# First recurrence: routing, weight splits and early mixing in odd steps

## The chip, the cores and the metric

The kernel runs on one core of a Trainium2 chip. The metric is the device time of one execution in microseconds (us), the median of three runs. All tensors stand in memory laid out for the kernel; the host only changes layouts.

## The reference, cut to what matters

Four layers follow each other on x, 128 sequences of 64 steps with 256 features, each added to its input:

```
x = x + L0(cond, x)        # gated recurrence over 64 steps
x = x + L1(x, ids, cond)   # mixture of 16 experts, rows routed by a hash of ids
x = x + L2(cond, x)        # gated recurrence
x = x + L3(x, cond)        # plain recurrence

L0, per step:  z = sigmoid(x_t W_z + h U_z + v_z);  r = sigmoid(x_t W_r + h U_r + v_r)
               hh = tanh(x_t W + (r * h) U + v_h);  h = (1 - z) * h + z * hh
L1:            dx = xprev - x;  xk = x + dx * time_maa_k;  xr = x + dx * time_maa_r
               e = ids * 5099 % 16;  pos = count of e before this row;  slot = 512 * e + pos if pos < 512
               y[slot] = relu(xk w_key[e])^2 w_value[e];  result = sigmoid(xr w_recept^T) * y
```

What L1 calls slot is known from ids alone: a running count of one-hot rows (`running`), the counts of the partitions before (`count_before`, a matmul), their sum, product, reduction and bounds (`place`). The sigmoid is called the receptance.

## The kernel before

Features lie on the 128 partitions in two halves (k), the 128 sequences along the free axis. A step t of the first recurrence is written by `pair_a`, two steps to a pair n = t // 2; q and s tell the pair's bank and the step in it. Every engine has its own instruction stream, in the order of the code, and waits on semaphores.

In a step TensorE multiplies h with U_r and U_z (`prod32`, L440), does part of the projection of the next pair (`project_x`, by `prod_split`, L461, three passes over a high and a low part), then multiplies rg with U_h, then goes on with the projection. ScalarE makes the sigmoids and the tanh (L848), the high part of x of the pair after next in even steps (`split_x`), and refills banks. VectorE makes rg = r * h (L1272), wh (L1275), the token-shift mix xk of the step before (`mix`, L1159), hh (L1284), the new h (L1289), the transpose of xk into quad (`turn`, L1166), in even steps the low part of x (`low_x`), and last what `spare(t)` gives it. GpSimd adds h to xs (L1538), makes dx (L1541), and scatters finished rows of xk to their slots with an indirect DMA (L1550). SyncE stores quad in four parts to `turned` (L372), loads a row back turned (`load_row`, L361) into a ring of four, and loads x. A row's place in the ring is free when its scatter has landed.

`sent_by(t)` is the number of rows scattered by step t: none until step SLOTS, then two a step until it has caught up, then one. `spare` is the list of extra work of VectorE: `running` in steps 0 and 1, `place` in steps 3 to 6, `low_matrix` (the low part of three weights for later layers) in steps 49 to 51, `early_xr` in steps 52 to 59: for pair n the difference of neighbours (L1204) and two mixing halves (L1210). EARLY = 10 pairs have their receptance computed around the end of the recurrence: `early_high` on ScalarE, `early_low` on VectorE, `early_rec` on TensorE. Pairs 8 and 9 of `early_xr` come behind the last step; their tiles are the ones of pairs 0 and 1. Behind that SyncE loads the first expert's rows (`load_rows`, L344, when all scatters have landed), TensorE turns them (`turn_first`, L574), and the experts begin.

VectorE's stream has pairs 0 to 3 and 24 to 31 written out and the others in a loop; ScalarE's has 0 to 5 and 24 to 31.

Of the kernel before, what the change touches and what calls it, by code (L numbers as in the profile page):

```python
# [40 lines left out]
B, T, D = 128, 64, 256  # L41
K = D // P
W = K * B
NP = T // 2
E, F = 16, 512
# [12 lines left out]
HELD = 4  # L58
EARLY = 10
RA = 15  # L60
SLOTS = 6
LAG = 3
TURN = T - 3
Q = P // 4
# [13 lines left out]
def build(nc, x, cond, ids, cmats, mats, smats, vecs, w_key, w_value, out, turned, rows, yrows):  # L78
    with ExitStack() as ctx:
# [28 lines left out]
        dx2 = [sb("dx2", [P, 2 * W])]  # L108
        xr = [sb("xr", [P, 2 * W])]
# [8 lines left out]
        with ExitStack() as phase:  # L118
# [5 lines left out]
            onehot = sb("onehot", [P, E, T])  # L124
# [96 lines left out]
        dx2_ready, xr_ready, xr_hi, xr_lo = sem("dx2_ready"), sem("xr_ready"), sem("xr_hi"), sem("xr_lo")  # L221
# [68 lines left out]
        def xr_slot(n):  # L290

            if n < 6:
                return wsrc[:, n, :, :].rearrange("p k d -> p (k d)")
            return (xr[0], dx2[0])[n - 6][:, :] if n < 8 else xr_slot(n - 8)

        def xrs_of(n):

# [22 lines left out]
        def _(sp):  # L320
# [43 lines left out]
            for t in range(TURN + 1):  # L364
                if t < TURN:
                    sp.wait_ge(quad_ready, t + 1)
                while loaded < t and (loaded < 4 or scatter_step(loaded - 4) <= t):
                    load_row(loaded)
                    loaded += 1
                if t < TURN:  # L370
                    for i in range(4):
                        sp.dma_start(turned[t * B:(t + 1) * B, i * 2 * Q:(i + 1) * 2 * Q].rearrange("(j b) c -> b j c", b=Q),  # L372
                                     quad[i * Q:(i + 1) * Q, t % 4, :].rearrange("b (j c) -> b j c", j=4))\
                          .then_inc(hop[t % 4], 16)
                n = FIRST + t
                if n < NP:
                    sp.wait_ge(x_in, loads_of(n) - 16)
                    sp.dma_start(xs[:, pair(n)], x[:, n * 2 * W:(n + 1) * 2 * W]).then_inc(x_in, 16)
                if n == NP:
                    sp.dma_start(wsrc[:, 3:6, :, :], smats[:, 3:6, :, :]).then_inc(wrest_in, 16)  # L380
                if n == NP + 1:
                    sp.dma_start(wm[:, L2_H:L3_H + 1, :, :], mats[:, L2_H:L3_H + 1, :, :]).then_inc(wrest_in, 16)
                if n in (NP + 2, NP + 4):
                    load_kv((n - NP - 2) // 2, (n - NP - 2) // 2)
# [43 lines left out]
        def _(pe):  # L428
# [82 lines left out]
            def pair_a(n, q):  # L511
                xn = split_of(xsp[:, 1 - q, :, :, :, :])
                for s in range(2):
                    t = 2 * n + s
                    more = exists(n + 1)
                    if isinstance(t, int) and t == 0:
                        continue
                    start = isinstance(t, int) and t == 1
                    for g, (m, done) in enumerate(((U_R, r_mm), (U_Z, z_mm), (U_H, c_mm))):
                        if s == 0 and isinstance(n, int) and n == 1:  # L520
                            pe.wait_ge(cond_in[g], 1)
                        if g == 2 and start:
                            pe.wait_ge(x_lo, 2)
                            project_x(0, 1, 1, xn).then_inc(proj_mm[0], 1)
                        elif g == 2:
                            if isinstance(t, int) and t == 2:
                                count_before()

                            if isinstance(n, int) and n == NP - 1:
                                early_rec(2 * s)  # L530
                            if more and s == 0:
                                pe.wait_ge(x_lo, n + 2)
                                project_x(0, n + 1, 1 - q, xn, 0, 4)
                            if more and s == 1:
                                project_x(1, n + 1, 1 - q, xn, 6, 10)
                        rhs = (lambda k: rg[:, k, :]) if g == 2 else (lambda k: h[:, s, half(k)])
                        prod32(step_of(gates[g][q], s), wm[:, m, :, :], rhs,
                               ready=(rh_ready, 2 * t - 2) if g == 2 else (h_ready, 2 * t)).then_inc(done, 1)

                    if more and s == 0:  # L540
                        project_x(0, n + 1, 1 - q, xn, 4).then_inc(proj_mm[0], 1)
                        project_x(1, n + 1, 1 - q, xn, 0, 6)
                    if more and s == 1:
                        project_x(1, n + 1, 1 - q, xn, 0 if start else 10).then_inc(proj_mm[1], 1)
                        project_x(2, n + 1, 1 - q, xn).then_inc(proj_mm[2], 1)
                    if isinstance(t, int) and t > TURN:
                        turn_rows(t - 1)
                    if isinstance(n, int) and n == NP - 1:
                        early_rec(1 + 2 * s)
# [180 lines left out]
        def _(act):  # L730
# [15 lines left out]
            def split_matrix(m):  # L746
                act.activation(wr_of(m)[:, m % 3, HI, :, :], wsrc[:, m, :, :], ACT.Copy).then_inc(ws_hi, 1)
# [60 lines left out]

            def spare(t):

                if t == T - 15:
                    act.wait_ge(wrest_in, 32)
                if T - 15 <= t < T - 12:
                    split_matrix(3 + t - (T - 15))
                if t == T - 5:
                    act.wait_ge(slots_ready, 1)
                    act.wait_ge(zfill, 16 * (ZPARTS + 1))
                    high_key(0, 0, 0)
                if t == T - 4:
                    early_high(0)  # L820
                if t == T - 3:
                    early_high(1)
                    high_value(0, 0, 0)
                if t == T - 2:
                    early_high(2)
                    early_sig(0)
                    early_high(3)
# [59 lines left out]
                act.wait_ge(vec_in, 16)  # L887
                seed_first(g)

            for n in range(6):  # L890
                pair_a(n, n % 2, n // 2)
            with act.Fori(3, NP // 2 - 4) as i:
                pair_a(2 * i, 0, i)
                pair_a(2 * i + 1, 1, i)
            for n in range(NP - 8, NP):
# [161 lines left out]
        def _(dve):  # L1057
# [66 lines left out]
            def low_matrix(m):  # L1124
                dve.wait_ge(ws_hi, m + 1 if m > 2 else ORDER.index(m) + 1)
                low(wr_of(m)[:, m % 3, LO, :, :], wsrc[:, m, :, :], wr_of(m)[:, m % 3, HI, :, :], ws_lo)
# [70 lines left out]
                f = [xrs[p][:, c, :, :, :].rearrange("p s k b -> p (s k b)") for c in (HI, LO)]  # L1197
                low(f[LO], xr[src][:, :], f[HI], xr_lo)

            def early_xr(n):  # L1200

                if n >= 8:
                    dve.wait_ge(xr_lo, n - 7)
                dve.tensor_tensor(xr_slot(n), xs[:, pair(n, before=1)], xs[:, pair(n)], ALU.subtract)\  # L1204
                   .then_inc(dx2_ready, 1)
                dve.wait_ge(dx2_ready, n + 1)
                xr3 = xr_slot(n).rearrange("p (s k b) -> p s k b", s=2, k=K)
                x3 = xs[:, pair(n)].rearrange("p (s k b) -> p s k b", s=2, k=K)
                for k in range(K):
                    a = dve.scalar_tensor_tensor(xr3[:, :, k, :], xr3[:, :, k, :], vec[:, V_MR, k:k + 1],  # L1210
                                                 x3[:, :, k, :], ALU.mult, ALU.add)
                a.then_inc(xr_ready, 1)
# [7 lines left out]
            def spare(t):  # L1220

                if t < 2:
                    running(t)
                if 3 <= t < 7:
                    place(t - 3)
                if T - 15 <= t < T - 12:
                    low_matrix(3 + t - (T - 15))
                if T - 12 <= t < T - 4:
                    early_xr(t - (T - 12))
                if t == T - 4:  # L1230
                    early_low(0)
                if t == T - 3:
                    early_low(1)
                    low_key(0, 0)
                if t == T - 2:
                    dve.tensor_scalar(stay[:, :], vec[:, V_MK, :], -1.0, 1.0, ALU.mult, ALU.add).then_inc(stay_ready, 1)
                    early_low(2)
                    early_low(3)
# [60 lines left out]
                    if isinstance(t, int):  # L1299
                        spare(t)  # L1300

            for n in range(4):
                pair_a(n, n % 2, n // 2)
            with dve.Fori(2, NP // 2 - 4) as i:
                pair_a(2 * i, 0, i)
                pair_a(2 * i + 1, 1, i)
            for n in range(NP - 8, NP):
                pair_a(n, n % 2, n // 2)

            t = T - 1  # L1310
# [6 lines left out]
            a.then_inc(xk_ready, 1)  # L1317
            dve.tensor_tensor(xs[:, at(t)], xs[:, at(t)], h[:, 0, :], ALU.add).then_inc(x1_ready, 1)
            early_low(5)
            early_xr(8)  # L1320
            early_low(6)
            early_xr(9)
            early_low(7)
            low_value(0, 0)
            early_low(8)
# [160 lines left out]
            n = EARLY + 3  # L1486
# [174 lines left out]
```

## Time and profile before

| | |
|---|---|
| median of three runs | 804.24 us (802.52 to 806.35) |
| profiled execution, device time | 805.41 us |
| span of the profile | 803.7 us |
| busy: TensorE, VectorE, ScalarE, GpSimd | 771.5, 628.9, 466.4, 280.0 us |
| chain that ended last: TensorE | 50% of the span |
| mean granted clock of TensorE | 0.997 |

The first recurrence takes roughly from 16 to 338 us. In the tables of rows below, a timeline has the start and the busy time in us, the engine, the line, the operation, the output and inputs by the program's names, and in brackets the idle time of the engine before it and what ended it. An engine called "SPq" is SyncE's queue, issuing DMAs.

### The profile page before, as it was taken

Reading aid. Unit: us, or ns where it says so; the run is one execution under the profiler, and the core shown is the slowest. Engines: PE = TensorE matmul, PEld = TensorE weight load, DVE = VectorE, ACT = ScalarE, POOL = GpSimd, SP = SyncE. Lnnn points to the kernel's source line nnn. Section 1 sums busy time; section 2 is a strip of 40 time slices with the busy share of each in tenths; the row PEclk is TensorE's granted clock in tenths of the full one; section 3 lists DMA queues with packets and bytes.
Section 4 is the critical chain, followed back from the end, with each engine's and each line's share of the span. In section 5 each row is a group of like instructions: output and inputs, shape, how many; then the busy total and the mean of one; then the engine's idle time right before and its main releaser. Section 6 shows DMA issues by size and latency. Waiting matters only on the chain.

```text
span 803.7 us, 18845 instructions
## 1 busy us (share of the span) xinstructions
PE 771.5 (96%) x6182; PEld 742.9 (92%) x6182; DVE 628.9 (78%) x1439; ACT 466.4 (58%) x1070; POOL 280.0 (35%) x296
## 2 busy tenths in 40 slices
PE   8999999999999988988999999997999999999996
PEld 8989999999999878977888898896999999999996
DVE  5877667676667888978888888867988889777772
ACT  5344444444444434656777777754667676666674
POOL 3337555555555545600000000006343434344411
PEclk9999999999999999999999999999999999999998
DMA  9956555663333222246786778513354544455543
GB/s 335 309 142 167 143 138 133 159 212 78 85 82 82 73 69 61 77 131 173 169 209 181 166 176 209 131 53 92 70 111 86 105 91 91 107 119 117 117 79 66
DMA packets 119052, 104.38 MB, mean 130 GB/s; under 512 B 72674, under 2 KB 97769, under 8 KB 118882
## 3 DMA queue, kind: packets, MB, share of 16 engines
q1 hardware_dynamic: 107826, 78.19, 36.2%
q0 software_dynamic: 10608, 24.77, 14.9%
q10 hardware_dynamic: 576, 0.92, 0.3%
q8 instruction: 19, 0.31, 0.2%
q14 instruction: 23, 0.19, 0.1%
HBM read 54.30 MB, written 49.68 MB: 129 GB/s over the span
## 4 chain that ended last, share of the span: by engine, by line
PE 50%; DVE 4%; ACT 1%; issue 1%; DMA 1%; ACTq 0%; DVEq 0%; POOLq 0%
PE bank L461 14%; PE bank L440 14%; PE bank L597 11%; PE bank L585 9%; PE bank L628 2%; DVE wvr L1122 0%; DVE hsq L1362 0%; DMA yrow<-yrows,slot_i 0%; DVE hidr L1122 0%; ACT hidr L920 0%; DVE wkr L1122 0%; DMA yrows<-yo 0%; DVE bank L1347 0%; DVE dx L1192 0%; DVE xsp L1122 0%
## 5 line engine op out<-in xcount | busy, mean ns | idle before, releaser
L440 PE MATMUL bank<-h,wm 128*128 128x128 f32 x2032 | 248.6, 275 | 0.8 <-ACT h L1000 0.8
L440 PEld LDWEIGHTS bank<-h,wm 128*128 128x128 f32 x2032 | 237.5, 192 | 1.4 <-ACT h L1000 1.0
L461 PE MATMUL bank<-xsp,wr_g 128*128 128x256 f32 x1152 | 165.9, 288 | 0.0
L1587 POOL DMA_INDIRECT yrow<-yrows,slot_i x64 | 71.8, 1122 | 224.3 <-DMA yrows<-yo 201.1
L461 PEld LDWEIGHTS bank<-xsp,wr_g 128*128 128x128 f32 x1152 | 143.9, 189 | 0.0
L597 PEld LDWEIGHTS bank<-wvr,hidr 128*128 128x128 f32 x768 | 93.0, 191 | 7.2 <-issue 7.1
L597 PE MATMUL bank<-wvr,hidr 128*128 128x256 f32 x768 | 95.4, 284 | 3.4 <-DVE hidr L1122 3.4
L1538 POOL TENSOR_TENSOR xs<-xs,h 128x256 f32<-128x256 f32 x63 | 46.4, 736 | 144.2 <-DVE h L1289 133.9
L585 PE MATMUL bank<-einr,wkr 128*128 128x512 f32 x384 | 93.4, 396 | 1.7 <-DVE einr L1122 1.2
L585 PEld LDWEIGHTS bank<-einr,wkr 128*128 128x128 f32 x384 | 70.0, 188 | 20.3 <-ACT hrel L929 5.1
L848 ACT ACTIVATE rg<-bank 128x256 f32<-128x256 f32 x63 | 24.2, 384 | 109.7 <-PE bank L440 109.7
L440 PE MATMUL bank<-rg,wm 128*128 128x128 f32 x504 | 67.8, 277 | 9.5 <-DVE rg L1272 9.3
L1596 POOL DMA_DIRECT2D out<-h x31 | 30.2, 974 | 129.4 <-ACT h L1000 117.2
L440 PEld LDWEIGHTS bank<-rg,wm 128*128 128x128 f32 x504 | 61.4, 191 | 12.2 <-DVE rg L1272 12.1
L1550 POOL DMA_INDIRECT rows<-ein,slot_i x64 | 67.5, 1055 | 12.3 <-issue 10.6
L1428 DVE TENSOR_TENSOR gz<-g,xs 128x128 f32<-128x128 f32 x128 | 34.1, 290 | 37.6 <-ACT g L988 37.0
L1272 DVE TENSOR_TENSOR rg<-rg,h 128x128 f32<-128x128 f32 x126 | 37.5, 337 | 32.3 <-ACT rg L848 32.1
L1541 POOL TENSOR_TENSOR dx<-xs 128x256 f32<-128x256 f32 x63 | 60.1, 954 | 4.9
L920 ACT ACTIVATE hidr<-hsq 128x512 fp32r<-128x512 f32 x64 | 40.2, 628 | 25.0 <-DVE hsq L1362 24.8
L461 PE MATMUL bank<-x2s,wr 128*128 128x256 f32 x372 | 51.6, 287 | 1.1 <-DVE x2s L1122 1.1
L832 ACT ACTIVATE bank<-v 128x512 f32<-128x512 f32 x90 | 51.5, 598 | 0.9
L461 PE MATMUL bank<-x3s,wr 128*128 128x256 f32 x372 | 51.5, 287 | 0.1
(137 smaller groups left out, 1248.4 us busy)
## 6 DMA issues: line engine op xcount, KB each, us to landing
rows<-zeros SPq DMA_DIRECT2D x4, 2048.0 KB
wkv<-w_key SPq DMA_DIRECT2D x16, 512.0 KB, 4.6
wkv<-w_value SPq DMA_DIRECT2D x16, 512.0 KB, 6.0
out<-xs SPq DMA_DIRECT2D x31, 256.0 KB, 3.1
out<-h POOLq DMA_DIRECT2D x31, 256.0 KB, 4.3
turned<-quad SPq DMA_DIRECT2D x244, 32.0 KB
ein<-turned SPq DMA_DIRECT2D x61, 128.0 KB, 2.0
ein<-rows SPq DMA_DIRECT2D x60, 128.0 KB, 5.7
```

What stands on the lines that cost most here:

```text
L440: mm = pe.matmul(dst(o), w[:, k, o * P:(o + 1) * P], rhs(k), start=start and o == 0 and k == 0, stop=k == K - 1, skip_group_check=True)
L461: mm = pe.matmul(pair_of(bk)[:, o, :, :], wr_of(m)[:, m % 3, a, k, o * P:(o + 1) * P], rhs(b, k), start=not seeds and (o, k, a, b) == (0, ...
L585: mm = pe.matmul(HB[f % 2][:, :], wkr[:, u, a, k, f * P:(f + 1) * P], einr[:, b, k, :], start=k == 0 and (a, b) == (HI, HI), stop=k == K - ...
L597: mm = pe.matmul(OB[2 * u + s // 2][:, (s % 2) * D:(s % 2 + 1) * D], hidr[:, a, f, s * P:(s + 1) * P], wvr[:, u, b, f, :], start=f == 0 an ...
L832: act.activation(gates[g][q][:, :], v2[:, g, :, :, :].rearrange("p k s b -> p (k s b)"), ACT.Copy)\
L920: act.activation(hidr[:, HI, f, :], hsq[:, f % 2, :], ACT.Copy).then_inc(hid_hi, 1)
L1272: dve.tensor_tensor(rg[:, k, :], rg[:, k, :], hp[:, half(k)], ALU.mult).then_inc(rh_ready, 1)
L1428: dve.tensor_tensor(gz[:, half(k)], g2[:, half(k)], xs[:, bass.ds(t * W + W + k * B, B)], ALU.mult)\
L1538: pool.tensor_tensor(xs[:, at(t)], xs[:, at(t)], h[:, 1 - u, :], ALU.add).then_inc(x1_ready, 1)
L1541: pool.tensor_tensor(dx[:, u, :], xs[:, at(t - 1)], xs[:, at(t)], ALU.subtract).then_inc(dx_ready, 1)
L1550: pool.indirect_dma_start(rows, bass.IndirectOffsetOnAxis(slot_i[:, t:t + 1], axis=0), row[:, u, :], None, bounds_check=last_slot, oob_is_ ...
L1587: pool.indirect_dma_start(yrow[:, u, :], None, yrows, bass.IndirectOffsetOnAxis(slot_i[:, t:t + 1], axis=0), bounds_check=zero_row, oob_is ...
```

## The change

`place` goes from steps 3, 4, 5, 6 to steps 5, 7, 9, 11, and `count_before`, the matmul before it, from step 2 to step 3. SLOTS goes from 6 to 11, so that scatters begin in step 12. The loads of the weights that `low_matrix` splits go from SyncE's steps 26 and 27 to 6 and 8; VectorE's splits go to steps 13, 15, 17 and ScalarE's to 12, 14, 16. `early_xr` is cut in two: `early_delta`, and two steps later `early_mix`, for all ten pairs in odd steps from 19 to 57. Pairs 8 and 9 get tiles of their own in `onehot`, which nothing reads any more behind `place`. VectorE's loop over pairs is written out in full, ScalarE's up to pair 9.

```diff
--- before.py
+++ after.py
@@ -58,7 +58,10 @@
 HELD = 4
 EARLY = 10
 RA = 15
-SLOTS = 6
+SLOTS = 11
+PLACE = 5
+SPLIT = 13
+MIX = 19
 LAG = 3
 TURN = T - 3
 Q = P // 4
@@ -291,7 +294,9 @@
 
             if n < 6:
                 return wsrc[:, n, :, :].rearrange("p k d -> p (k d)")
-            return (xr[0], dx2[0])[n - 6][:, :] if n < 8 else xr_slot(n - 8)
+            if n < 8:
+                return (xr[0], dx2[0])[n - 6][:, :]
+            return onehot[:, (n - 8) * E // 2:(n - 7) * E // 2, :].rearrange("p e t -> p (e t)")
 
         def xrs_of(n):
 
@@ -376,9 +381,9 @@
                 if n < NP:
                     sp.wait_ge(x_in, loads_of(n) - 16)
                     sp.dma_start(xs[:, pair(n)], x[:, n * 2 * W:(n + 1) * 2 * W]).then_inc(x_in, 16)
-                if n == NP:
+                if t == 6:
                     sp.dma_start(wsrc[:, 3:6, :, :], smats[:, 3:6, :, :]).then_inc(wrest_in, 16)
-                if n == NP + 1:
+                if t == 8:
                     sp.dma_start(wm[:, L2_H:L3_H + 1, :, :], mats[:, L2_H:L3_H + 1, :, :]).then_inc(wrest_in, 16)
                 if n in (NP + 2, NP + 4):
                     load_kv((n - NP - 2) // 2, (n - NP - 2) // 2)
@@ -523,7 +528,7 @@
                             pe.wait_ge(x_lo, 2)
                             project_x(0, 1, 1, xn).then_inc(proj_mm[0], 1)
                         elif g == 2:
-                            if isinstance(t, int) and t == 2:
+                            if isinstance(t, int) and t == 3:
                                 count_before()
 
                             if isinstance(n, int) and n == NP - 1:
@@ -808,10 +813,10 @@
 
             def spare(t):
 
-                if t == T - 15:
+                if t == SPLIT - 1:
                     act.wait_ge(wrest_in, 32)
-                if T - 15 <= t < T - 12:
-                    split_matrix(3 + t - (T - 15))
+                if t in (SPLIT - 1, SPLIT + 1, SPLIT + 3):
+                    split_matrix(3 + (t - SPLIT + 1) // 2)
                 if t == T - 5:
                     act.wait_ge(slots_ready, 1)
                     act.wait_ge(zfill, 16 * (ZPARTS + 1))
@@ -887,9 +892,9 @@
                 act.wait_ge(vec_in, 16)
                 seed_first(g)
 
-            for n in range(6):
+            for n in range(10):
                 pair_a(n, n % 2, n // 2)
-            with act.Fori(3, NP // 2 - 4) as i:
+            with act.Fori(5, NP // 2 - 4) as i:
                 pair_a(2 * i, 0, i)
                 pair_a(2 * i + 1, 1, i)
             for n in range(NP - 8, NP):
@@ -1197,12 +1202,13 @@
                 f = [xrs[p][:, c, :, :, :].rearrange("p s k b -> p (s k b)") for c in (HI, LO)]
                 low(f[LO], xr[src][:, :], f[HI], xr_lo)
 
-            def early_xr(n):
-
-                if n >= 8:
-                    dve.wait_ge(xr_lo, n - 7)
+            def early_delta(n):
+
                 dve.tensor_tensor(xr_slot(n), xs[:, pair(n, before=1)], xs[:, pair(n)], ALU.subtract)\
                    .then_inc(dx2_ready, 1)
+
+            def early_mix(n):
+
                 dve.wait_ge(dx2_ready, n + 1)
                 xr3 = xr_slot(n).rearrange("p (s k b) -> p s k b", s=2, k=K)
                 x3 = xs[:, pair(n)].rearrange("p (s k b) -> p s k b", s=2, k=K)
@@ -1221,12 +1227,14 @@
 
                 if t < 2:
                     running(t)
-                if 3 <= t < 7:
-                    place(t - 3)
-                if T - 15 <= t < T - 12:
-                    low_matrix(3 + t - (T - 15))
-                if T - 12 <= t < T - 4:
-                    early_xr(t - (T - 12))
+                if PLACE <= t < PLACE + 8 and (t - PLACE) % 2 == 0:
+                    place((t - PLACE) // 2)
+                if t in (SPLIT, SPLIT + 2, SPLIT + 4):
+                    low_matrix(3 + (t - SPLIT) // 2)
+                if MIX <= t < MIX + 4 * EARLY and (t - MIX) % 4 == 0:
+                    early_delta((t - MIX) // 4)
+                if MIX <= t < MIX + 4 * EARLY and (t - MIX) % 4 == 2:
+                    early_mix((t - MIX) // 4)
                 if t == T - 4:
                     early_low(0)
                 if t == T - 3:
@@ -1299,12 +1307,7 @@
                     if isinstance(t, int):
                         spare(t)
 
-            for n in range(4):
-                pair_a(n, n % 2, n // 2)
-            with dve.Fori(2, NP // 2 - 4) as i:
-                pair_a(2 * i, 0, i)
-                pair_a(2 * i + 1, 1, i)
-            for n in range(NP - 8, NP):
+            for n in range(NP):
                 pair_a(n, n % 2, n // 2)
 
             t = T - 1
@@ -1317,9 +1320,7 @@
             a.then_inc(xk_ready, 1)
             dve.tensor_tensor(xs[:, at(t)], xs[:, at(t)], h[:, 0, :], ALU.add).then_inc(x1_ready, 1)
             early_low(5)
-            early_xr(8)
             early_low(6)
-            early_xr(9)
             early_low(7)
             low_value(0, 0)
             early_low(8)
```

## Rows read from the trace of the kernel before

**Rows 1.** waits in the first recurrence: who, releaser; total us, times, longest.

```profile
ACT rg L848 <- PE bank L440: 109.7, 63, 2.3
...
PE bank L440 <- DVE rg L1272: 9.3, 12, 1.3
...
PE bank L461 <- DVE xsp L1122: 0.6, 2, 0.4
...
PE bank L461 <- DVE xrs L1122: 0.5, 1, 0.5
```

**Rows 2.** timeline, VectorE, undisturbed steps: start, busy (us), line, op, idle before.

```profile
59.98 0.49 DVE L1289 TENSOR_TENSOR h<-hh,wh 128x128 f32<-128x128 f32 x2
...
64.78 0.49 DVE L1289 TENSOR_TENSOR h<-hh,wh 128x128 f32<-128x128 f32 x2
...
66.88 0.49 DVE L1272 TENSOR_TENSOR rg<-rg,h 128x128 f32<-128x128 f32 x2 [1.25 <-ACT rg L848]
```

**Rows 3.** timeline of VectorE while slots are worked out (steps 3 to 5).

```profile
32.82 0.49 DVE L1289 TENSOR_TENSOR h<-hh,wh 128x128 f32<-128x128 f32 x2
...
35.23 0.91 DVE L1272 TENSOR_TENSOR rg<-rg,h 128x128 f32<-128x128 f32 x2
...
39.89 1.75 DVE L1108 TENSOR_TENSOR count<-count,onehot 128x1024 f32<-128x1024 f32 x1
...
44.92 1.91 DVE L1110 TENSOR_REDUCE pos<-count 128x64 f32<-128x1024 f32 x1
```

**Rows 4.** timeline of VectorE from the first of the later splits to step 60.

```profile
256.92 0.49 DVE L1289 TENSOR_TENSOR h<-hh,wh 128x128 f32<-128x128 f32 x2
...
257.69 1.08 DVE L1122 TENSOR_TENSOR wr<-wsrc,wr 128x512 fp32r<-128x512 f32 x1
...
261.72 0.49 DVE L1289 TENSOR_TENSOR h<-hh,wh 128x128 f32<-128x128 f32 x2
...
271.86 0.49 DVE L1289 TENSOR_TENSOR h<-hh,wh 128x128 f32<-128x128 f32 x2
...
275.69 0.48 DVE L1272 TENSOR_TENSOR rg<-rg,h 128x128 f32<-128x128 f32 x2
...
278.16 0.49 DVE L1289 TENSOR_TENSOR h<-hh,wh 128x128 f32<-128x128 f32 x2
...
319.27 0.49 DVE L1289 TENSOR_TENSOR h<-hh,wh 128x128 f32<-128x128 f32 x2
```

**Rows 5.** one line's instructions: count, ns least/median/most, first and last start.

```profile
L1204 DVE TENSOR_TENSOR wsrc<-xs x8: 680/1088/1212, 273.6 to 340.3; 128x512 f32<-128x512 f32 x8
...
L1210 DVE SCALAR_TENSOR_TENSOR wsrc<-wsrc,vec,xs x16: 472/484/837, 274.9 to 341.4; 128x256 f32<-128x256 f32 x16
```

**Rows 6.** GpSimd: all of line L1541; its timeline with two scatters a step.

```profile
L1541 POOL TENSOR_TENSOR dx<-xs x63: 725/1056/1598, 16.4 to 331.8; 128x256 f32<-128x256 f32 x63
...
65.37 0.72 POOL L1538 TENSOR_TENSOR xs<-xs,h 128x256 f32<-128x256 f32 x1 [0.44 <-DVE h L1289]
```

**Rows 7.** timeline of VectorE and TensorE in step 2.

```profile
24.99 0.48 DVE L1272 TENSOR_TENSOR rg<-rg,h 128x128 f32<-128x128 f32 x2
...
25.22 0.37 PE L492 MATMUL bank<-total,lower 128*128 128x16 f32 x2 [1.06 <-DVE total L1096]
...
25.99 1.05 PE L440 MATMUL bank<-rg,wm 128*128 128x128 f32 x8
```

**Rows 8.** timeline of SyncE's queue, the longest step with two row loads.

```profile
65.66 2.41 SPq L361 DMA_DIRECT2D ein<-turned  x2
...
68.11 2.14 SPq L372 DMA_DIRECT2D turned<-quad  x4
```

**Rows 9.** TensorE and SyncE between recurrence and experts; the load's size, us to landing.

```profile
347.24 1.04 PE L574 MATMUL bank<-ident,ein 128*128 128x128 f32 x8
...
341.83 0.40 SPq L344 DMA_DIRECT2D ein<-rows  x1
...
ein<-rows SPq DMA_DIRECT2D x1, 512.0 KB, 4.1
```

## The prediction

> **What bounds the kernel now.** I read the page's span first, then the table of waits over the first recurrence, then VectorE's and TensorE's timelines there, and last the stretch between the recurrence and the experts. The waits are short: TensorE's matmuls with U stand idle for rg (the reset gate times h, made by VectorE) 12 times, 9.3 us in all, and a few more microseconds go to the weight splits xsp and xrs of the early receptances [rows 1]. The timelines say in which steps. I call the start of the op that writes the new h (L1289) the beat of a step. In undisturbed steps it comes every 4.80 us, and rg starts 2.10 us after it, after a gap of 1.25 us in which VectorE waits for ScalarE [rows 2]. From the beat at 59.98 to that at 256.92 there are 41 steps of 4.803 us: nothing is lost there [rows 2, 4]. Two stretches are slower. From 32.82 to 59.98 are five steps in 27.16 us, 3.15 us over five undisturbed ones; these carry the four parts of `place` in steps 3 to 6 [rows 2, 3]. From 256.92 to 319.27 are eleven steps in 62.35 us, 9.52 us over; these carry three `low_matrix` and eight `early_xr` [rows 4]. So the reader is to see TensorE nearly full, with 12.67 us lost exactly where VectorE has extra work at the end of a step.
>
> **The rule that prices a piece.** After beat 271.86 VectorE did the regular split of x (even steps have one) and a whole `early_xr`; rg came 3.83 us after the beat and the next beat 6.30 us after it, 1.50 us late [rows 4]. So a beat is late by the start of rg less 2.33 us; from the undisturbed 2.10 there are 0.23 us of cover. A piece in an odd step, which has no split of x, starts 0.77 us after the beat (the `low_matrix` at 257.69), so it has about 1.5 us.
>
> **The change part by part.**
>
> *Removed.* The 9.52 us of steps 49 to 59 and the 3.15 us of steps 3 to 6 go, and the work comes back as smaller pieces in odd steps.
>
> *Weight splits at steps 13, 15, 17.* The one at 257.69 was already in an odd step: 1.08 us, and the beats around it are 4.80 us apart [rows 4]. Three times nothing. ScalarE's half of each split goes to the even step before, behind its tanh; there ScalarE waited for TensorE ahead of the next reset gate, 1.7 us in the mean (109.7 over 63) [rows 1], so this too costs nothing; without that cover it would cost about what VectorE's op of that size takes alone, 0.7 us [rows 5].
>
> *Ten deltas at steps 19, 23 to 55.* The same shape as that split. Their durations run from 680 to 1212 ns [rows 5]; the long ones came behind the split of x. In the odd step I take 1.08 us, which ends 1.85 us after the beat, ahead of the 2.10 us at which ScalarE frees rg. Nothing.
>
> *Ten mixes at steps 21, 25 to 57.* A mix is two halves of 484 ns (472 to 837) [rows 5]; no row shows one directly behind the transpose. Alone they end 1.65 us after the beat: nothing. But GpSimd works at the same time: its sum into xs starts 0.59 us after the beat and takes 0.72 us, and its dx follows, 0.73 us alone but 1.06 us in the median [rows 6]. The row of the `low_matrix` shows what meeting does: 1.08 us in place of 0.68, the 0.40 that the sum still had to run. So the first half ends at 0.77 + 0.40 + 0.48 = 1.65; by then dx (due at 1.39) is pending, and if it goes first the second half waits to about 2.1 and ends at 2.59, with rg at 2.5: 0.18 us late. The upper end is 0.5 us, what the `place` part with a long op and a delayed rg pays (below). Between 0 and 0.5 I take 0.18, as the sum with dx in between is nearest to what these rows show of two neighbours in turn: ten mixes, 1.8 us (0 to 5).
> The Trainium skill has a rule for this (page "SBUF — State Buffer", section "Who interferes with whom"): a VectorE instruction with two SBUF inputs and a GpSimd instruction that reads SBUF use one read interface in turn, each holding it for its whole length. By it dx would part the two halves each time and the ten cost these 1.8 us; by the longest row of a half alone, 837 ns, rg would come in time and they would cost nothing. The trace agrees with the rule as far as 1.08 against 0.68 us goes; no row shows the parted mix.
>
> *The four parts of `place`, now in steps 5, 7, 9, 11.* The first was in an odd step already: rg started 2.41 us after the beat at 32.82 and took 0.91 in place of 0.49 us [rows 2, 3], in effect 2.83: 0.50 late, unchanged. The second (1.75 us in an even step [rows 3], some 0.5 of it waiting for dx) waits 0.40 for the sum and runs about 1.2, to 2.4; dx is then due and holds rg up as in the first: 0.5. The third, 1.91 us with one input [rows 3], was in an odd step too: 0.77 + 1.95 = 2.72, so 0.39. The fourth is five short linked ops; I bound it by 0 and the first's 0.50 and take 0.50. Sum 1.9 us (0.9, if the two moved ones fit, to 2.5) in place of 3.15: 1.25 gained.
>
> *`count_before` from step 2 to 3.* TensorE's queue stood 1.06 us for the totals, then ran four projection matmuls, and U began at 25.99, though rg was done at 25.47 [rows 7]. In step 3 the totals are long there. I gain 0.52 us and pay the two small matmuls, at most the 0.37 us of their row [rows 7] and less where they overlap, in a step that has no idle time: 0.3 (0 to 0.5).
>
> *Two `early_xr` leave the stretch behind the recurrence.* Each is 0.68 + 0.88 us there [rows 5], 3.1 in all on VectorE, ahead of splits that TensorE waits for: 0.6 and 0.5 us [rows 1]. Those waits go, since ScalarE's halves are done earlier. What is late next is the load of the first expert's rows: issued at 341.83, landing in 4.1 us, at 345.9; TensorE's first use is at 347.24 [rows 9]. So at most 1.3 us; I take 1.1 (0.5 to 1.3).
>
> *Scatters, five steps later.* GpSimd sends two rows a step from step 12 to step 20 in place of steps 7 to 10, then one a step as before, so the last scatter stays. In such a step its queue still waited 0.44 us for h [rows 6], so sum and dx are in time. Behind a waiting scatter stands the next sum and dx, for which VectorE's xk waits, and that stands ahead of hh and h. SyncE loads two rows per step in steps 12 to 18, and each load waits for an earlier scatter; behind it in the queue stand the four stores of quad and a load of x. The longest such step ran from 65.66 to 70.25 for loads and stores [rows 8], 4.6 us plus 0.4 for the issue of x (as the issue at 341.83 [rows 9]); of the loads' 2.4 us 1.6 are a wait, for a row stored only just before; in the new order the rows are old by then. Nothing, with the cover that the quads are four deep. The two weight loads moved to steps 6 and 8 add two issues to SyncE's queue and pass no wait; ScalarE needs them in step 12.
>
> *Loops written out on ScalarE and VectorE.* The steps in the loop and those written out have the same 4.80 us: nothing.
>
> **The sum.** 9.52 - 1.8 + 1.25 + 0.3 + 1.1 = 10.4 us. The profiled execution took 805.41 us (span 803.7), 1.2 above the median of 804.24; 805.4 - 10.4 = 795.0, and from the median 793.8.
>
> **The rivals.**
> (a) *The mixes are free as well*: the halves go through ahead of dx. For it: dx is due only 0.1 us or so before the first half lets go. Then 1.8 more, and with `place` at its low end 2.8 more: 791.
> (b) *The odd step has no room*: every piece pays what the first `place` pays. 27 pieces (4, 3, 10 and 10) at 0.5 are 13.5 us against 12.67 removed; with 1.4 gained at the ends, 803.6, no change. Against it speaks the `low_matrix` at no cost.
> (c) *Slower, by the scatters*: in steps 12 to 18 SyncE waits for two scatters each time, as long as it did once at 65.66. Two such waits make 2 x 0.4 + 2 x 1.6 + 2.1 + 0.4 = 6.5 us a step, 1.7 over the beat; once the four quads and four rows are used up GpSimd, dx and h follow: seven steps, 12 us, so 806, and above 808 if each wait is 1.8 us. It decides as soon as SyncE's queue needs over 4.80 us in a step for longer than four steps. Against it: GpSimd never waited for a row in the four steps that did the same.
>
> **How the numbers follow.** Forecast 0.62, (a) 0.27, (b) 0.06, (c) 0.05, of which 0.04 over the bound. Differences of under 0.5% (4 us) I count as no change, about what can be told apart. So faster 0.90, same 0.06, slower 0.04. With the bounds of all terms the gain lies between 5.5 and 14; with the spread of the three times (802.5 to 806.4) beside it I give 789.8 to 798.5.
>
> **What would show it.** Beats 4.80 us apart from step 12 to step 59, except 4.98 behind each mix; a mix of some 1.8 us with dx between its halves; the four `place` steps 0.4 to 0.5 us over; no wait of TensorE for the splits behind the recurrence, and the turn of the first expert's rows held by its load. It is wrong if the deltas or splits in odd steps cost time, if xk waits for dx in steps 12 to 20, or if the experts start no earlier against the last beat.

## The result, and the profile after

In four runs of each, side by side, the changed kernel took 793.71 us (791.77 to 796.54) and the kernel before 805.17 us (802.52 to 806.35): ratio 0.9851, 95% interval 0.9821 to 0.9881. The profiled execution took 793.52 us, span 791.8 us. The forecast was 793.8.

The page of the changed kernel: span, busy time of the engines, and the group of matmuls that need rg, with its idle time at the right.

```profile
span 791.8 us, 18600 instructions
...
PE 770.0 (97%) x6182; PEld 743.4 (94%) x6182; DVE 639.8 (81%) x1439; ACT 466.0 (59%) x1070; POOL 285.4 (36%) x296
...
L445 PE MATMUL bank<-rg,wm 128*128 128x128 f32 x504 | 67.4, 277 | 1.5 <-DVE rg L1280 1.4
```

TensorE's work is the same as before, in a shorter span; VectorE is even busy for 11 us longer (639.8 against 628.9): its ops meet GpSimd's more often, as the run with a small dx below shows, in which it is busy for 626.8 us. The waits of the first recurrence, to be read beside [rows 1] (engine, line, releaser; total us, times, longest):

```profile
ACT rg L853 <- PE bank L445: 109.8, 63, 2.3
...
DVE rg L1280 <- ACT rg L853: 12.7, 45, 1.2
...
PE bank L445 <- DVE rg L1280: 1.4, 4, 0.7
...
PE bank L466 <- DVE xsp L1127: 0.2, 1, 0.2
```

TensorE's wait for rg fell from 9.3 us in 12 places to 1.4 us in 4. VectorE's beats show where (timeline of VectorE, as in [rows 2 to 4]; the writing of h is now L1297): the whole stretch with `place` (steps 5 to 11), the first of its parts, a weight split, a mix, and the end of step 60.

```profile
36.53 0.49 DVE L1297 TENSOR_TENSOR h<-hh,wh 128x128 f32<-128x128 f32 x2
...
42.28 1.44 DVE L1110 TENSOR_TENSOR count<-count,before 128x1024 f32<-128x1024 f32 x1
43.76 0.91 DVE L1280 TENSOR_TENSOR rg<-rg,h 128x128 f32<-128x128 f32 x2
...
76.84 0.50 DVE L1297 TENSOR_TENSOR h<-hh,wh 128x128 f32<-128x128 f32 x2
...
81.64 0.49 DVE L1297 TENSOR_TENSOR h<-hh,wh 128x128 f32<-128x128 f32 x2
...
82.42 1.09 DVE L1127 TENSOR_TENSOR wr<-wsrc,wr 128x512 fp32r<-128x512 f32 x1
...
86.45 0.50 DVE L1297 TENSOR_TENSOR h<-hh,wh 128x128 f32<-128x128 f32 x2
...
120.07 0.49 DVE L1297 TENSOR_TENSOR h<-hh,wh 128x128 f32<-128x128 f32 x2
...
120.84 1.68 DVE L1216 SCALAR_TENSOR_TENSOR wsrc<-wsrc,vec,xs 128x256 f32<-128x256 f32 x2
122.44 0.48 DVE L1280 TENSOR_TENSOR rg<-rg,h 128x128 f32<-128x128 f32 x2
...
124.91 0.49 DVE L1297 TENSOR_TENSOR h<-hh,wh 128x128 f32<-128x128 f32 x2
...
307.73 0.49 DVE L1297 TENSOR_TENSOR h<-hh,wh 128x128 f32<-128x128 f32 x2
```

From 36.53 to 76.84 are eight steps in 40.31 us, 1.9 us over eight of 4.803. A split in an odd step costs nothing (81.64 to 86.45). A mix makes the next beat come after 4.84 us (120.07 to 124.91). From 76.84 to 307.73 are 48 steps in 230.89 us, 0.35 over. The two late beats of steps 62 and 63 (1.1 and 1.5 us) are as they were; the work that stands there was not moved.

Two smaller places, TensorE's timeline: in step 2 it waits for rg and no longer for the totals, and behind the recurrence the first expert's rows are turned when their load lands.

```profile
24.66 1.16 PE L445 MATMUL bank<-rg,wm 128*128 128x128 f32 x8 [0.70 <-DVE rg L1280]
...
334.43 1.09 PE L579 MATMUL bank<-ident,ein 128*128 128x128 f32 x8 [0.34 <-DMA ein<-rows]
```

The last beat before it starts at 324.71, so the turn comes 9.7 us after it; before it was 347.24 [rows 9] less 336.25, 11.0 us.

### The profile page after: what moved, and what is told of

Read it like the earlier page. It is cut to its first block, busy times and chain, and to the rows that moved or that the text cites. A ratio compares the mean times of both kernels' runs of the same rounds, so it can differ in the third digit from the quotient of the medians.

```text
span 791.8 us, 18600 instructions
## 1 busy us (share of the span) xinstructions
PE 770.0 (97%) x6182; PEld 743.4 (94%) x6182; DVE 639.8 (81%) x1439; ACT 466.0 (59%) x1070; POOL 285.4 (36%) x296
## 4 chain that ended last, share of the span: by engine, by line
PE 88%; DVE 6%; DMA 2%; ACT 2%; issue 1%; POOL 0%; ACTq 0%; DVEq 0%; POOLq 0%; SPq 0%
PE bank L445 35%; PE bank L466 30%; PE bank L602 11%; PE bank L590 10%; PE bank L633 2%; DMA wc<-cmats 1%; DMA ein<-rows 1%; ACT bank L837 1%; DMA yrow<-yrows,slot_i 0%; DVE hsq L1363 0%; DMA rows<-ein,slot_i 0%; DVE wkr L1127 0%; DVE rg L1280 0%; DVE wvr L1127 0%; DMA yrows<-yo 0%
## 5 line engine op out<-in xcount | busy, mean ns | idle before, releaser
L1588 POOL DMA_INDIRECT yrow<-yrows,slot_i x64 | 73.8, 1154 | 224.3 <-DMA yrows<-yo 200.7
L1551 POOL DMA_INDIRECT rows<-ein,slot_i x64 | 67.0, 1046 | 13.0 <-issue 11.5
L1542 POOL TENSOR_TENSOR dx<-xs 128x256 f32<-128x256 f32 x63 | 63.9, 1015 | 4.9
L993 ACT ACTIVATE g<-bank,vec 128x128 f32<-128x128 f32 x128 | 40.1, 364 | 20.4 <-PE bank L445 19.4
L1280 DVE TENSOR_TENSOR rg<-rg,h 128x128 f32<-128x128 f32 x126 | 41.5, 368 | 12.9 <-ACT rg L853 12.7
```

What stands on the lines that cost most here:

```text
L993: act.activation(g2[:, half(k)], pair_of(banks[q])[:, k, s, :], ACT.Sigmoid, bias=vec[:, V_B2, k:k + 1]).then_inc(g_sig, 1)
L1280: dve.tensor_tensor(rg[:, k, :], rg[:, k, :], hp[:, half(k)], ALU.mult).then_inc(rh_ready, 1)
L1542: pool.tensor_tensor(dx[:, u, :], xs[:, at(t - 1)], xs[:, at(t)], ALU.subtract).then_inc(dx_ready, 1)
L1551: pool.indirect_dma_start(rows, bass.IndirectOffsetOnAxis(slot_i[:, t:t + 1], axis=0), row[:, u, :], None, bounds_check=last_slot, oob_is_ ...
L1588: pool.indirect_dma_start(yrow[:, u, :], None, yrows, bass.IndirectOffsetOnAxis(slot_i[:, t:t + 1], axis=0), bounds_check=zero_row, oob_is ...
```

## The experiments

Theory A is the prediction's: a beat is late by the start of rg (from the beat before) less 2.33 us, plus what rg itself takes over its usual 0.49 us, and nothing else of the change counts. The rivals are named with each run. "Late" means over 4.803 us; beats are read from each run's own profile, as they are not touched by what happens later. Runs came in three sets with their own runs of the kernel before (805.78, 806.24 and 804.36 us).

**Whole pieces in ten odd steps.**

```diff
-                if MIX <= t < MIX + 4 * EARLY and (t - MIX) % 4 == 0:
-                    early_delta((t - MIX) // 4)
                 if MIX <= t < MIX + 4 * EARLY and (t - MIX) % 4 == 2:
+                    early_delta((t - MIX) // 4)
                     early_mix((t - MIX) // 4)
```

> The changed kernel, but the delta and the mix of a pair stand in one odd step, ten such steps in place of twenty. Theory A (a beat is late by the start of rg less 2.33 us): rg comes about 3.04 us after the beat, as behind such a whole piece in the kernel before, so each of ten beats is 0.7 us late in place of 0.04: 7.1 - 0.4 = 6.7 us longer than the changed kernel, about 800.4 us. Theory B (the gain comes from having the work spread early over the recurrence, from the loops written out and from the later scatters, not from the size of a piece): no difference to the changed kernel, 793.7 us.

799.73 us, ratio 0.9939 (0.992 to 0.9958). Ten beats are 0.70 to 0.71 us late, all others as in the changed kernel: 6.7 us longer, as A says. VectorE's timeline at the first of them:

```profile
119.41 0.50 DVE L1296 TENSOR_TENSOR h<-hh,wh 128x128 f32<-128x128 f32 x2
...
120.18 1.08 DVE L1207 TENSOR_TENSOR wsrc<-xs 128x512 f32<-128x512 f32 x1
121.30 1.23 DVE L1216 SCALAR_TENSOR_TENSOR wsrc<-wsrc,vec,xs 128x256 f32<-128x256 f32 x2
122.45 0.48 DVE L1279 TENSOR_TENSOR rg<-rg,h 128x128 f32<-128x128 f32 x2
...
124.92 0.49 DVE L1296 TENSOR_TENSOR h<-hh,wh 128x128 f32<-128x128 f32 x2
```

rg starts 3.04 us after the beat; 3.04 - 2.33 = 0.71. So cutting the pieces is worth 6.7 us: work spread just as early, in whole pieces, does not have them.

**The routing back in steps 3 to 6, scatters late.**

```diff
-                if PLACE <= t < PLACE + 8 and (t - PLACE) % 2 == 0:
-                    place((t - PLACE) // 2)
+                if 3 <= t < 7:
+                    place(t - 3)
...
-                            if isinstance(t, int) and t == 3:
+                            if isinstance(t, int) and t == 2:
                                 count_before()
```

> The changed kernel, but the four parts of place stand in steps 3 to 6 again and count_before in step 2; scatters still begin in step 12. Theory A: the beats of steps 4 to 7 are late by 3.15 us in all in place of 1.9, and the beats of steps 2 and 3 together by 0.4 us more: 1.65 us longer, about 795.4 us. Theory B (later slots and scatters are what pays): no difference to the changed kernel.

795.12 us, ratio 0.9873 (0.9842 to 0.9903). The beats of steps 4 to 7 are 0.51, 1.23, 0.40 and 1.04 us late, those of the kernel before to 0.02 us; steps 2 and 3 together take 0.41 us more than in the changed kernel. 1.7 us by the beats: A.

**Late scatters alone, in the kernel before.**

```diff
-SLOTS = 6
+SLOTS = 11
```

> The kernel before, with scatters beginning in step 12 in place of step 7 and nothing else changed. Theory A: the scatters are off the path, no difference to the kernel before, 805 us, beats 4.80 us apart from step 8 to 49. Theory B (the scatters beside place cost part of the 12 us): some microseconds shorter. Rival c of the prediction (rows come too late with two scatters a step for nine steps): up to 12 us longer, with xk waiting for dx.

805.78 us, ratio 1.0008 (0.9993 to 1.0023). The steps between beats are those of the kernel before to 0.03 us. The scatters neither pay nor cost, which also goes against rival (c).

**Loops written out, in the kernel before.**

```diff
-            for n in range(4):
-                pair_a(n, n % 2, n // 2)
-            with dve.Fori(2, NP // 2 - 4) as i:
-                pair_a(2 * i, 0, i)
-                pair_a(2 * i + 1, 1, i)
-            for n in range(NP - 8, NP):
+            for n in range(NP):
                 pair_a(n, n % 2, n // 2)
```

(and ScalarE's up to pair 9.)

> The kernel before, with VectorE's loop over pairs written out in full and ScalarE's up to pair 9, nothing else changed. Theory A: no difference to the kernel before, 805 us, since steps in the loop and steps written out had the same 4.80 us. Theory B (the loop's register work or fetching its code cost time): several microseconds shorter, with undisturbed beats under 4.80 us.

806.48 us, ratio 1.0008 (0.9992 to 1.0024), undisturbed beats 4.80 us: no gain, to 0.2%.

**Two pairs behind the recurrence again.**

```diff
-                if MIX <= t < MIX + 4 * EARLY and (t - MIX) % 4 == 0:
+                if MIX <= t < MIX + 4 * 8 and (t - MIX) % 4 == 0:
...
             early_low(5)
+            early_delta(8)
+            early_mix(8)
             early_low(6)
+            early_delta(9)
+            early_mix(9)
             early_low(7)
```

(The condition of `early_mix` is cut to eight pairs alike.)

> The changed kernel, but deltas and mixes of pairs 8 and 9 stand behind the recurrence again, in the order of the kernel before. Theory A: two mixes less in odd steps save 0.1 us; TensorE waits again for the splits of the last receptances, and the turn of the first expert's rows comes 11.0 us after the last beat in place of 9.7: 1.2 us longer in all, about 794.9 us. Theory B (the load of the first expert's rows sets that stretch whatever VectorE does): no difference.

793.96 us, ratio 0.9847 (0.9832 to 0.9863): the time alone can't tell it from the changed kernel. TensorE's timeline does:

```profile
326.16 1.63 PE L466 MATMUL bank<-xsp,wr 128*128 128x256 f32 x12 [0.17 <-DVE xsp L1127]
328.30 1.68 PE L466 MATMUL bank<-xrs,wr 128*128 128x256 f32 x12 [0.51 <-DVE xrs L1127]
330.42 3.42 PE L466 MATMUL bank<-xsp,wr 128*128 128x256 f32 x24 [0.44 <-DVE xsp L1127]
...
335.10 1.03 PE L579 MATMUL bank<-ident,ein 128*128 128x128 f32 x8
```

The waits of 0.51 and 0.44 us are back (the one of 0.17 stands in the changed kernel too, at 326.75), and the turn comes 10.98 us after the last beat (324.12), without a wait for the load: 1.26 us later than in the changed kernel.

**GpSimd's dx cut to 8 columns.**

```diff
-                pool.tensor_tensor(dx[:, u, :], xs[:, at(t - 1)], xs[:, at(t)], ALU.subtract).then_inc(dx_ready, 1)
+                pool.tensor_tensor(dx[:, u, 0:8], xs[:, bass.ds(t * W, 8)], xs[:, bass.ds(t * W + W, 8)], ALU.subtract).then_inc(dx_ready, 1)
```

(dx is set to zero once, at the start.)

> The changed kernel, but GpSimd's dx computes only 8 of its 256 columns in each step (the rest of dx stays zero, so xk leaves out most of the token shift). Theory A with GpSimd's dx holding VectorE's two-input ops up: the two halves of a mix run without dx between them, some 1.3 us in place of 1.68, and their beats are 4.80 us apart; the first two parts of place cost under 0.1 us each in place of 0.5; the fourth under 0.2; the third, with one input, still 0.4. About 1.6 us shorter than the changed kernel. Rival (a mix is long by itself behind the transpose, dx has no part in it): mixes stay at 1.68 us, place at 0.5 us each, no difference.

790.44 us, ratio 0.9802 (0.9786 to 0.9817). The parts of `place` cost 0.09, 0.08, 0.39 and nothing; no beat behind a mix is late. VectorE's timeline at the first part of `place`, where rg takes 0.49 us again in place of 0.91, and at the first mix:

```profile
41.79 0.49 DVE L1299 TENSOR_TENSOR h<-hh,wh 128x128 f32<-128x128 f32 x2
...
44.20 0.49 DVE L1282 TENSOR_TENSOR rg<-rg,h 128x128 f32<-128x128 f32 x2
...
46.68 0.49 DVE L1299 TENSOR_TENSOR h<-hh,wh 128x128 f32<-128x128 f32 x2
...
119.97 1.21 DVE L1218 SCALAR_TENSOR_TENSOR wsrc<-wsrc,vec,xs 128x256 f32<-128x256 f32 x2
121.29 0.53 DVE L1282 TENSOR_TENSOR rg<-rg,h 128x128 f32<-128x128 f32 x2
```

1.21 us in place of 1.68, so dx does hold the mix up, and the first, second and fourth parts of `place`. The third part, a reduction with one input, costs the same with and without dx. But it is not only ops with two inputs that are held: in the fourth part it is an op with one tensor input, here with the small dx and then in the changed kernel:

```profile
72.55 0.24 DVE L1120 TENSOR_SCALAR slot_f<-ef 128x64 f32<-128x64 f32 x1
...
72.94 0.77 DVE L1118 TENSOR_SCALAR slot_f<-ef 128x64 f32<-128x64 f32 x1
```

From the first beat to the turn of the first expert's rows it took 312.7 us in place of 314.6, 1.9 us shorter where 1.6 were expected. The time fell by more, 3.3 us (793.71 to 790.44). Most of the rest lies behind the turn, where the profile took 456.2 us in place of 457.4; the mean clock was 0.997 in each of these runs (see the last section).

**Even steps.**

```diff
-MIX = 19
+MIX = 20
```

> The changed kernel, but the ten deltas and ten mixes stand one step later, in even steps, behind the split of x. Theory A: a delta ends with rg at about 2.9 us after the beat, 0.57 late, as the weight split in an even step of the kernel before; a mix about the same; twenty beats at 0.6 in place of ten at 0.04: about 11.5 us longer, 805 us, all of the gain gone. Theory B (small pieces pay whatever step they stand in): no difference to the changed kernel.

806.19 us, ratio 0.9999 (0.9988 to 1.001): the whole gain is gone. Beats behind a delta are 0.57 to 0.58 us late and those behind a mix 0.70 to 0.71; between the first two one more beat is 0.13 us late, with no piece ahead of it. VectorE's timeline at the first delta:

```profile
115.73 0.49 DVE L1297 TENSOR_TENSOR h<-hh,wh 128x128 f32<-128x128 f32 x2
...
117.50 1.21 DVE L1207 TENSOR_TENSOR wsrc<-xs 128x512 f32<-128x512 f32 x1
118.64 0.48 DVE L1280 TENSOR_TENSOR rg<-rg,h 128x128 f32<-128x128 f32 x2
...
121.10 0.49 DVE L1297 TENSOR_TENSOR h<-hh,wh 128x128 f32<-128x128 f32 x2
```

rg starts 2.91 us after the beat; 2.91 - 2.33 = 0.58. That makes 12.4 us by the beats more than the changed kernel, where 11.5 were expected.

**Halved parts of `place`, and once more beside the changed kernel.**

```diff
-SLOTS = 11
-PLACE = 5
-SPLIT = 13
-MIX = 19
+SLOTS = 17
+PLACE = 3
+SPLIT = 19
+MIX = 25
...
-                    link(dve.tensor_tensor(count3, count3, onehot[:, :, :], ALU.mult))
+                    link(dve.tensor_tensor(count3[:, es, :], count3[:, es, :], onehot[:, es, :], ALU.mult))
...
             early_low(7)
-            low_value(0, 0)
+            early_delta(9)
+            early_mix(9)
             early_low(8)
             early_low(9)
+            low_value(0, 0)
```

(es is half of the experts; the sum is halved alike, the reduction by steps, the last part by its ops. Nine pairs in place of ten stand in odd steps, and ScalarE's stream is written out up to pair 11.)

> The changed kernel, with each of the four parts of place cut in two halves for odd steps 3 to 17, slots known in step 17, weight splits in steps 19 to 23, nine deltas and mixes from step 25 on, the tenth pair behind the recurrence, ahead of the last two splits, and the value weights' split behind those. Theory A: each half ends before rg is due, so the 1.9 us of place go to under 0.3; the stretch behind the recurrence stays as it is, as one pair's 1.6 us have room there: 1.6 us shorter than the changed kernel, about 792.1. Rival (each extra piece has a price of its own, some 0.3 to 0.5 us): no shorter or up to 2 us longer.

> The changed kernel once more, on the same chip and beside the same runs of the kernel before as the kernel with halved parts. Theory A: its beats are the same as in its first profile (1.9 us lost to place, 0.04 behind each mix); what differs from run to run lies behind the recurrence, where the granted clock falls once or twice for some microseconds, 1.7 us each time. So 792 to 796 us, and the time from the turn of the first expert's rows to the end is some 455.7 us with no fall seen and up to 459 with two.

> The kernel with halved parts of place once more, beside the changed kernel. Theory A: its first expert's rows are turned 1.6 us earlier after the first beat than in the changed kernel, whatever the clock does later; medians 1.6 us apart if the clock falls as often in both, at the edge of what five rounds can tell. Rival: the two are the same by the beats too.

First 792.57 us, ratio 0.9824 (0.9808 to 0.9839). In the shared set 793.17 us, ratio 0.9844 (0.9821 to 0.9868), beside 793.71 us, ratio 0.986 (0.984 to 0.9881), for the changed kernel: the times don't separate the two. The beats do: none of the eight halves is late, but two single beats (13 and 31) are 0.13 us late in both profiles. They have no piece ahead of them. In the first profile rg starts there some 0.45 us after ScalarE's sigmoid ends, elsewhere 0.14 us after it, and so it is at the odd beat of the run with even steps; the cause stays open. VectorE's timeline of one half and the rg behind it:

```profile
51.15 0.49 DVE L1302 TENSOR_TENSOR h<-hh,wh 128x128 f32<-128x128 f32 x2
...
51.93 1.07 DVE L1117 TENSOR_TENSOR count<-count,onehot 128x512 f32<-128x512 f32 x1
53.28 0.66 DVE L1285 TENSOR_TENSOR rg<-rg,h 128x128 f32<-128x128 f32 x2 [0.28 <-ACT rg L853]
...
55.95 0.49 DVE L1302 TENSOR_TENSOR h<-hh,wh 128x128 f32<-128x128 f32 x2
```

From the first beat to the turn of the first expert's rows it took 313.0 and 313.1 us, the changed kernel 314.6 in both of its profiles: 1.5 us shorter. One pair behind the recurrence, placed there, costs nothing (9.7 and 9.8 us from last beat to turn).

## Why the prediction was right

Compared term by term, by the beats of the two profiles:

| term | predicted us | measured us |
|---|---|---|
| deltas and weight splits in odd steps | 0 | 0 |
| ten mixes | 1.8 | 0.4 |
| four parts of `place` | 1.9 | 1.9 (0.51, 0.51, 0.40, 0.49) |
| `count_before` | 0.3 gained | 0.4 gained |
| handover to the experts | 1.1 gained | 1.27 gained |
| scatters, loops | 0 | 0 |

By these terms the gain is 12.1 us, where the sum had 10.4. By the medians it is 11.5 us (805.17 less 793.71). That 793.8 and 793.71 us lie so close is luck: the gain came out 1.1 us larger than forecast, and the kernel before 0.9 us slower than the 804.24 us from which the forecast was taken.

**The rule of 2.33 us** held for every moved piece in every run: for the whole piece in an odd step, for the even steps and for `place`. In the first two parts of `place` it needs the length of rg with it, as the prediction had it: rg starts 2.42 us after the beat and takes 0.91 us in place of 0.49 (41.34 to 43.76), in effect 2.84. The price of the fourth part was the upper end of a bound and no working; that it was met (0.49 us) is luck, though dx is behind it too, since it vanishes with dx cut.

**The mixes** are the one term of the wrong size, 0.4 us in place of 1.8, nearer to the nothing of rival (a). The mechanism was the forecast's and not the rival's: dx stands between the halves, and without it a mix takes 1.21 us. But rg starts 2.37 us after the beat (120.07 to 122.44), not 2.51. GpSimd's timeline of that step, and ahead of it dx beside the first part of `place`:

```profile
42.72 1.60 POOL L1542 TENSOR_TENSOR dx<-xs 128x256 f32<-128x256 f32 x1
...
120.65 0.73 POOL L1539 TENSOR_TENSOR xs<-xs,h 128x256 f32<-128x256 f32 x1 [0.45 <-DVE h L1297]
121.45 0.79 POOL L1542 TENSOR_TENSOR dx<-xs 128x256 f32<-128x256 f32 x1
```

dx took 0.79 us, hardly more than its least of 0.725 [rows 6], and ran from 1.38 to 2.17 us after the beat. The prediction let the second half begin when dx ends, at about 2.1 (1.39 + 0.73), and end at 2.59. It ended at 2.45 (120.84 + 1.68), so with the 0.48 us of a half alone it was under way by 1.97, 0.20 us ahead of dx's recorded end. The step that failed is thus the wait, taken at the whole recorded length of dx. The other rows say the same: dx beside the first part of `place` took 0.87 us over 0.73, so by this count it was under way at 43.59, 0.13 us ahead of the recorded end of the count (42.28 + 1.44). The prediction's own row had it too: by its figures the sum still had 0.54 us to run when the `low_matrix` began (0.59 + 0.72 - 0.77), and 0.40 was added; it read these as one. With 0.23 us of cover, 0.14 us in a duration is 0.04 or 0.18 us in the step, ten times over: a term near its threshold can't be sized better than its durations. Here the rule of the Trainium skill (page "SBUF — State Buffer", section "Who interferes with whom") holds as far as dx and a half take turns; that each holds the interface for the whole of its recorded length does not fit these overlaps of 0.13 to 0.20 us.

**The handover** went as said, its limit included: TensorE waits for the load (0.34 us), so a further gain in VectorE's work there is worth nothing. That TensorE waited for the splits because of the two pairs was shown by putting them back. (By [rows 1] the waits for the splits were 1.1 us, not a few.)

**The scatters.** SyncE did wait in the steps with two row loads, as rival (c) has it (SyncE's queue from 60 to 125 us; total us, times, longest), and the steps with the longest issuing, of which this is one, look like that of [rows 8]:

```profile
SPq L73 <- DMA rows<-ein,slot_i: 11.8, 11, 2.8
...
87.33 2.19 SPq L366 DMA_DIRECT2D ein<-turned  x2
89.56 1.87 SPq L377 DMA_DIRECT2D turned<-quad  x4
91.48 0.43 SPq L383 DMA_DIRECT2D xs<-x  x1
```

From 87.33 to 91.91 are 4.6 us, under the beat, and VectorE's beats there are 4.80 us apart, so no backlog builds up. The rival had 3.2 us of waits in each of seven steps; the 11.8 us are 1.7 a step. So it failed at the point it had named. A queue that holds over a beat's work was not tried.

**What the sum left out.** The gains of the recurrence and handover add up to 12.1 us (9.17 + 1.25 + 0.41 + 1.27, the first being 9.52 less 0.35), and the span is 11.9 us shorter. Two things that were not forecast nearly cancel. The first beat came 0.67 us earlier (20.52 before, 19.85 after), ahead of all work that was moved. Over the twelve profiles it lies between 19.12 and 20.52 us, at 19.85 and 20.17 in the two of the changed kernel; the two latest, 20.48 and 20.52, are the two with the loops kept, which is too few to say whether writing them out has a part in it. And from the turn to the end of the span it took 457.4 us in place of 456.5; the last section shows with what that goes.

## What to carry to other kernels

In a recurrence bound by one engine, measure from its beat how late a helper's result may come. Here that one number (2.33 us), with the length of the result's own op, priced every piece of side work put into a step, and the thirteen deltas and splits that stayed below it cost nothing. Put side work where the step is empty and cut it below that number, and where two engines take turns at memory count the other one's op with the piece. When the times scatter by more than the effect, read the beats of a stage that the scatter doesn't reach.

## What the runs showed of the hardware

The runs of one kernel differ by 4 us, and the profiles show where most of it lies: in the granted clock of TensorE behind the recurrence (the first beat, 19.12 to 20.52 us over all profiles, adds to it). Stages of the first profile with halved parts (columns: stretch, its length, busy time of each engine, granted clock, share of DMA, GB/s):

```profile
356.00:364.00 8.00, 7.82 (x51) 7.76 (x52) 6.96 (x11) 4.29 (x8) 0.00 (x0) 0.79 0.31 45
364.00:528.00 164.00, 163.33 (x1032) 143.99 (x1031) 137.16 (x194) 117.89 (x197) 0.00 (x0) 1.00 0.65 163
528.00:536.00 8.00, 6.11 (x39) 5.93 (x40) 5.37 (x14) 2.46 (x4) 6.25 (x6) 0.79 0.23 67
536.00:560.00 24.00, 20.47 (x173) 19.63 (x172) 20.03 (x48) 12.86 (x35) 9.51 (x9) 1.00 0.25 77
```

The same places in the kernel before with late scatters:

```profile
347.26:380.00 32.74, 27.98 (x170) 23.98 (x169) 28.57 (x42) 22.04 (x36) 0.00 (x0) 1.00 0.55 142
380.00:530.00 150.00, 150.00 (x941) 131.98 (x940) 128.77 (x181) 108.36 (x181) 0.00 (x0) 1.00 0.69 172
530.00:560.00 30.00, 24.17 (x197) 23.13 (x196) 22.99 (x50) 14.24 (x29) 12.92 (x12) 1.00 0.23 71
```

Twice the clock lies at 0.79 over 8 us, between its levels of 1.2 and 2.4 GHz; 0.21 x 8 is 1.7 us of work not done at the full level. Both times TensorE had just waited several times, in the first expert and between the experts and the next layer. The waits are the same where the clock doesn't fall: in the first expert 3.0, 1.1 and 0.5 us with the fall, and 3.0, 1.2 and 0.5 us in the run with late scatters. So what decides on a fall stays open. In every profile with falls they lie at the first of these places or at both. From the turn of the first expert's rows to the end it took 455.7 to 456.5 us in the four profiles with a mean clock of 0.997 or 0.998, 457.2 to 457.5 in the three with 0.995, and 458.7 to 459.1 in the five with 0.993: steps of about 1.7 us, none, one or two falls. The changed kernel's first profile had one of them, at 356 us, and the kernel before none: one fall, with the 0.8 us by which the profiles without one differ, covers the 0.9 us that it lost behind the turn.
